# Sparse span one-hots in a graph layer: chunks interleaved in twos, built behind the tile one-hots, and group 0's windows taken two per gap

### What does this kernel compute?

```python
x: (6250, 256) f32; src, dst: (200000,) int32, dst sorted
agg   = segment_sum(x[src], dst, 6250)                     # (6250, 256)
h     = relu(agg @ W_rel + b_rel + x @ W_root)             # (6250, 512)
gates = h @ W_ih.T + b_ih + b_hh;  i, f, g, o = split(gates, 4)
c     = sigmoid(i) * tanh(g)
out   = layernorm(x + (sigmoid(o) * tanh(c)) @ W_fc + b_fc)
```

### What does the change do?

It does three things. The two one-hot buffers of a span step, which held 4 chunks interleaved element by element (so that one chunk's columns stood 8 bytes apart), hold 2 x 2 chunks: two pairs, and within a pair the chunks interleaved (columns 4 bytes apart). VectorE builds the span one-hots of a gap straight behind that gap's tile one-hots, ahead of the normalising, the high-half addition and the cell products of the gap. And the windows are spread otherwise: group 0 takes two in each gap (8, 8 and 6 in turns 0 to 2), so its products fall in turns 3 and 4 and its dense turn is turn 5; group 1 takes one a gap over turns 6 to 11 (two in the last gap), with the products in turns 12 and 13 and its dense turn 14. (Before, its first gap of each turn took two, and its dense turn was 15.) Two small moves come with it: the normalising of the group two back goes from gap 0 to gap 1, and the store of it from behind gap 1 to behind gap 2 on ScalarE.

```diff
@@ -18,7 +18,7 @@
 WINDOWS = DENSE * GROUP_WINDOWS
 SPANS = DENSE * GN // SN
 EARLY_WINDOWS = 3
-SLOTS = (2, 1, 1, 1)
+FIRST_SLOTS, SLOTS = (2, 2, 2, 2), (1, 1, 1, 1)
 SRC_HI = -(-N_NODES // P)
 SCOLS = SN * SRC_HI
 WCOLS = WN * SRC_HI
@@ -26,6 +26,7 @@
 X_BATCHES = SRC_HI // X_BATCH
 CHUNK = P
 QC = 4
+PQ = QC // 2
 CHUNKS = -(-N_EDGES // CHUNK)
 STEPS = -(-CHUNKS // QC)
 CHUNK_COLS = STEPS * QC + QC
@@ -78,7 +79,7 @@
     for k in range(DENSE):
         past = (k + 1) * GROUP_WINDOWS
         while w < past:
-            wins = list(SLOTS)
+            wins = list(SLOTS if k > 0 else FIRST_SLOTS)
             while sum(wins) > past - w:
                 wins[wins.index(max(wins))] -= 1
             if past - w - sum(wins) == 1:
@@ -139,7 +140,7 @@
             return ctx.enter_context(nc.semaphore(name))
 
         iota_f = sb("iota_f", [P, P])
-        iota_h = sb("iota_h", [P, SCOLS, QC], f16)
+        iota_h = sb("iota_h", [P, SCOLS, 2], f16)
         tile_first = sb("tile_first", [P, TILES])
         span_key = sb("span_key", [P, SPANS])
         ident = sb("ident", [P, P])
@@ -155,10 +156,10 @@
         rows = sb("rows", [P, RING * QC, D_ROW], f32r)
         onehot = sb("onehot", [P, HOTS * QC, TN + 1], f32r)
         rel = sb("rel", [P, PAIRS, QC], f16)
-        hot_lo = sb("hot_lo", [P, PAIRS, P, QC], f16)
-        hot_key = sb("hot_key", [P, PAIRS, SCOLS, QC], f16)
+        hot_lo = sb("hot_lo", [P, PAIRS, PQ, P, 2], f16)
+        hot_key = sb("hot_key", [P, PAIRS, PQ, SCOLS, 2], f16)
         adj = sb("adj", [P, SRC_HI, GN])
-        xs = hot_key[:, :, :, :].rearrange("p s k c -> p (s k c)")[:, 0:2 * X_BATCH * D_IN].bitcast(f32).rearrange("p (b d) -> p b d", b=X_BATCH)
+        xs = hot_key[:, :, :, :, :].rearrange("p s q k c -> p (s q k c)")[:, 0:2 * X_BATCH * D_IN].bitcast(f32).rearrange("p (b d) -> p b d", b=X_BATCH)
         agg_n = sb("agg_n", [TN, 2, D_IN])
         x_t = sb("x_t", [P, KI, GN])
         x_n = sb("x_n", [TN, 2, D_IN])
@@ -318,7 +319,7 @@
                 g.iota(nodes[:, :], pattern=[[unit, SPANS]], base=base, channel_multiplier=0, **imprecise).then_inc(const_made, 1)
             g.memset(ones[:, :], 1.0).then_inc(const_made, 1)
             g.iota(iota_f[:, :], pattern=[[1, P]], base=0, channel_multiplier=0, **imprecise).then_inc(const_made, 1)
-            g.iota(iota_h[:, :, :], pattern=[[1, SCOLS], [0, QC]], base=0, channel_multiplier=0, **imprecise).then_inc(const_made, 1)
+            g.iota(iota_h[:, :, :], pattern=[[1, SCOLS], [0, 2]], base=0, channel_multiplier=0, **imprecise).then_inc(const_made, 1)
             g.memset(zero_bf[:, :], 0.0).then_inc(const_made, 1)
             g.memset(ident[:, :], 0.0).then_inc(const_made, 1)
             pool.wait_ge(const_made, 10)
@@ -396,7 +397,7 @@
                             half = pe.snap(s % PAIRS, min_val=0, max_val=PAIRS - 1)
                             pe.wait_ge(pairs_ready, s + 1)
                             for j in range(QC):
-                                last = mm(o, hot_lo[:, ds(half, 1), :, j].squeeze(1), hot_key[:, ds(half, 1), :, j].squeeze(1), start=False, stop=False)
+                                last = mm(o, hot_lo[:, ds(half, 1), j // 2, :, j % 2].squeeze(1), hot_key[:, ds(half, 1), j // 2, :, j % 2].squeeze(1), start=False, stop=False)
                             last.then_inc(pairs_summed, 1)
                         pe.reg_add(pair_0, pair_0, n)
                     marker(bank[:, 0:WCOLS]).then_inc(win_done, 1)
@@ -644,7 +645,7 @@
                         node += wins[j] * WN
                     if j + 1 < len(batches):
                         load_batch(k, batches[j + 1])
-                    if j == 1 and g2 is not None:
+                    if j == 2 and g2 is not None:
                         store(n - 2, g2)
                 sums_t(n, ps_win if dense else ps_tr)
                 relu(n)
@@ -811,11 +812,12 @@
                     dve.wait_ge(pairs_summed, s + 1)
                     v.tensor_scalar(rel[:, ds(half, 1), :].squeeze(1), key[:, ds(c, QC)], span_key[:, at:at + 1] if static else span_key[:, ds(at, 1)],
                                     None, ALU.subtract).then_inc(rel_made, 1)
-                    v.tensor_tensor(hot_lo[:, ds(half, 1), :, :].squeeze(1), iota_h[:, 0:P, :],
-                                    src_lo[:, ds(c, QC)].unsqueeze(1).to_broadcast([P, P, QC]), ALU.is_equal)
+                    v.tensor_tensor(hot_lo[:, ds(half, 1), :, :, :].squeeze(1), iota_h[:, 0:P, :].unsqueeze(1).to_broadcast([P, PQ, P, 2]),
+                                    src_lo[:, ds(c, QC)].rearrange("p (q c) -> p q c", c=2).unsqueeze(2).to_broadcast([P, PQ, P, 2]), ALU.is_equal)
                     dve.wait_ge(rel_made, s + 1)
-                    v.tensor_tensor(hot_key[:, ds(half, 1), :, :].squeeze(1), iota_h[:, :, :],
-                                    rel[:, ds(half, 1), :].to_broadcast([P, SCOLS, QC]), ALU.is_equal).then_inc(pairs_ready, 1)
+                    v.tensor_tensor(hot_key[:, ds(half, 1), :, :, :].squeeze(1), iota_h[:, :, :].unsqueeze(1).to_broadcast([P, PQ, SCOLS, 2]),
+                                    rel[:, ds(half, 1), :].squeeze(1).rearrange("p (q c) -> p q c", c=2).unsqueeze(2).to_broadcast([P, PQ, SCOLS, 2]),
+                                    ALU.is_equal).then_inc(pairs_ready, 1)
                 dve.reg_add(pair_0, pair_0, n)
 
             def visit(t, s, u, hot):
@@ -901,7 +903,8 @@
                 for j in range(KH):
                     if parts[j] is not None:
                         part_hots(t, *parts[j])
-                    if j == 0 and back >= 2:
+                    windows_at(w, wins, j)
+                    if j == 1 and back >= 2:
                         normalise(n - 2)
                     if j >= 1 and parts[j - 1] is not None and parts[j - 1][1] == 1:
                         add_high(t, parts[j - 1][0])
@@ -911,7 +914,6 @@
                         out_gate(n - 1, j - 2)
                     if j == KH - 1 and parts[j] is not None and parts[j][1] == 1:
                         add_high(t, parts[j][0])
-                    windows_at(w, wins, j)
                 if back >= 1:
                     cell_product(n - 1, 3)
                     out_gate(n - 1, 2)
```

### What does the profiler show before the change?

How to read it: one execution, slowest core, us unless ns; L and a number is a source line. 1 busy time by engine, 2 the same in 40 slices (tenths; PEclk the granted TensorE clock), 3 DMA queues, 4 the chain that set the end, 5 groups by cost and what they waited for, 6 DMA issues and landing times.

```text
span 1735.2 us, 28751 instructions
## 1 busy us (share of the span) xinstructions
PE 1435.9 (83%) x6194; PEld 1128.6 (65%) x6195; DVE 708.4 (41%) x1482; ACT 372.3 (21%) x697; POOL 1263.1 (73%) x1464
## 2 busy tenths in 40 slices
PE   0266557687787789899989889989999999999997
PEld 0133345364555568788777667678888877788886
DVE  8966325255262332213554554422233333333332
ACT  0000011021121221213323223222133222223333
POOL 3668778788787877777757787665763778778772
PEclk9996568798887899899989989999999999999999
DMA  8776676776677778887747667666764677777773
GB/s 272 276 240 183 197 203 192 200 207 187 198 207 199 215 208 270 244 254 218 201 145 216 201 198 216 175 212 213 246 193 120 201 220 213 217 216 214 214 219 90
DMA packets 135705, 360.45 MB, mean 208 GB/s; under 512 B 20207, under 2 KB 58636, under 8 KB 134006
## 3 DMA queue, kind: packets, MB, share of 16 engines
q0 software_dynamic: 91840, 301.01, 59.4%
q10 hardware_dynamic: 39864, 41.96, 7.7%
q1 hardware_dynamic: 3936, 16.62, 2.5%
HBM read 340.31 MB, written 19.20 MB: 207 GB/s over the span
## 4 chain that ended last, share of the span: by engine, by line
PE 34%; POOL 22%; DMA 19%; issue 13%; DVE 6%; DVEq 4%; ACT 1%; POOLq 1%; SPq 0%; ACTq 0%
POOL rows L352 21%; DMA rows<-x_parts,idx 17%; PE ps_blk L485 11%; PE ps_agg L424 6%; PE ps_win L412 4%; PE ps_y L493 3%; PE ps_blk L467 3%; PE ps_blk L472 3%; PE ps_win L399 2%; DMA hot_key<-in_xb 2%; DVEq L812 1%; POOL idx L338 1%; DVE hot_key L817 1%; DVEq L802 1%; DVE rows L694 1%
## 5 line engine op out<-in xcount | busy, mean ns | idle before, releaser
L352 POOL DMA_INDIRECT rows<-x_parts,idx x1148 | 1154.3, 1005 | 398.1 <-issue 320.9
L485 PE MATMUL ps_blk<-cell,wih_sb 128*128 128x250 f32 x2400 | 544.8, 384 | 2.2 <-issue 1.6
L424 PE MATMUL ps_agg<-rows,onehot 128*125 x1308 | 396.8, 454 | 144.6 <-SPq L309 127.0
L485 PEld LDWEIGHTS ps_blk<-cell,wih_sb 128*128 128x128 f32 x2400 | 461.8, 195 | 71.4 <-issue 12.8
L424 PEld LDWEIGHTS ps_agg<-rows,onehot 128*125 128x125 f32 x1308 | 265.3, 209 | 238.4 <-issue 183.9
L825 DVE SCALAR_TENSOR_TENSOR onehot<-iota_f,tile_first,dst_u 128x500 f32 x327 | 242.1, 742 | 328.2 <-PE ps_agg L424 224.5
L613 ACT ACTIVATE cell<-ps_blk,bg_sb 128x250 f32<-128x250 f32 x300 | 140.5, 469 | 526.6 <-PE ps_blk L485 526.6
L399 PE MATMUL ps_win<-hot_key,hot_lo 128*128 x516 | 127.9, 397 | 67.4 <-DVE hot_key L817 60.7
L399 PEld LDWEIGHTS ps_win<-hot_key,hot_lo 128*128 x516 | 59.0, 115 | 126.1 <-issue 90.6
L812 DVE TENSOR_SCALAR rel<-key,span_key x163 | 42.2, 259 | 163.7 <-issue 128.4
L817 DVE TENSOR_TENSOR hot_key<-iota_h,rel 128x980 f16 x163 | 108.0, 663 | 0.1
(11 more groups left out here) (113 smaller groups left out, 744.5 us busy)
## 6 DMA issues: line engine op xcount, KB each, us to landing
rows<-x_parts,idx POOLq DMA_INDIRECT x1148, 3.7
hot_key<-in_xb ACTq DMA_DIRECT2D x14, 896.0 KB, 7.2
x_t<-in_xT ACTq DMA_DIRECT2D x25, 250.0 KB, 3.7
x_n<-in_x ACTq DMA_DIRECT2D x25, 250.0 KB
out<-y ACTq DMA_DIRECT2D x25, 250.0 KB
x_parts<-rows SPq DMA_DIRECT2D x6, 1024.0 KB, 4.7
rows<-in_x ACTq DMA_DIRECT2D x8, 512.0 KB, 10.6
x_parts<-wih_sb SPq DMA_DIRECT2D x2, 1024.0 KB, 3.8
```

Of the source, the lines that this page charges most:

```text
L352: g.indirect_dma_start(rows_f[:, k * QC + j, :], None, x_parts, bass.IndirectOffsetOnAxis(ap=idx[:, k, j:j + 1], axis=0)).then_inc(landed[ ...
L424: ins = mm(o, onehot[:, hot * QC + j, 0:TN], rows[:, ds(slot + j, 1), :].squeeze(1), start=(first and j == 0), stop=False)
L485: last = mm(o, wih_sb[:, k, col:col + P], h_t[:, k, :], start=(k == 0), stop=(k == KH - 1))
```

### How fast was the old version?

| what | value |
|---|---|
| time, median of 3 | 1732.85 us (1732.84 to 1735.09) |
| the profiled execution's own time | 1737.03 us |
| span of the profiled execution | 1735.2 us |
| PE (TensorE matmul) busy | 1435.9 us, 83% |
| POOL (GpSimd) busy | 1263.1 us, 73% |
| DVE (VectorE) busy | 708.4 us, 41% |
| ACT (ScalarE) busy | 372.3 us, 21% |

### What did the forecast say?

Gathers bound the kernel to about 700 us, TensorE to about 1250 us. Matmuls 15 us, waits 12 us and the moved dense turn, capped at some 50 us by GpSimd, were taken as 36 us off: 1697 us, range 1678 to 1722.

### What happened to the run time?

The edit saved 1.8% of the run time.

| | before | new |
|---|---|---|
| time, median | 1732.84 us (1727.88 to 1735.09, 4 runs) | 1701.51 us (1700.89 to 1705.36, 4 runs) |
| ratio | | 0.9822, 95% interval 0.9802 to 0.9842 |
| span of the profiled execution | 1735.2 us | 1703.5 us |

The account below looks back on a forecast made before the run.

Parts of the forecast that it names:

- the frame: Whole kernel: gathers bound it to about 700 us, TensorE from 700 to about 1250 us; behind that nothing changes.
- the move of the dense turn: Group 0's dense turn, gates and half its product move before 700 us, more than enough to bring GpSimd to its ceiling.
- the price of the span matmuls: Some 200 span matmuls behind 700 us start closer than 0.24 us with columns 4 bytes apart: up to 25 us, say 15.
- the step on VectorE's order: TensorE's 14.9 us of waits for the first gap's second window mostly vanish, with one window and earlier one-hots: 12 us.
- the sum of its terms: GpSimd at 79% instead of 67% busy caps the whole saving at some 50 us; not all comes, 36 us off.
- The 15 us between 800 and 900 us: GpSimd at 79% busy instead of 67% saves about 15 us between 800 and 900 us.
- the 30 us between 1100 and 1300 us: GpSimd back at its ceiling saves 30 us between 1100 and 1300 us.
- The first half of the risk that was named: VectorE compares runs of two fp16 elements slower than runs of four; part of the way to 1750 us; slower 0.08.
- The other half: Two windows a gap hold up TensorE and, through the ring, gathers in turns 0 to 2; part of 1750 us.

### Why was the prediction right, and which of its terms missed?

The forecast was 36 us off (1697 us, 1678 to 1722); measured were 31 us (1701.51 us). The gain has two main causes, of about equal size: the new spread of the windows, 14 us, and VectorE's new order, 13 us. Of the steps that the forecast was built from, the frame and the move of the dense turn held; the price of the span matmuls failed, and the step on VectorE's order came out at its size by luck.

**The frame was right: the gathers cap the kernel, and the gain is where TensorE holds them up.** Where nothing holds it up, GpSimd begins some 38 gathers of 128 rows in 50 us, one each 1.3 us. Before, it fell to 25 from 850 to 900 us, in the turn behind the dense turn of group 0 (TensorE sums only 28 chunks in each of these two turns, from 783 to 873 us, so the ring fills and GpSimd has to wait), and to 31, 28, 33 and 20 in the slices from 1150 to 1350 us, around the products and the dense turn of group 1. In the new kernel the first hole is gone (37), and the second is 50 us sooner and costs less (31, 33, 30, 31 from 1100 to 1300 us, then 38: from 1100 to 1350 us 163 gathers, against 149). The times at which TensorE begins the last layer in a turn, read from both traces, say it in another way:

```
                        turn 12     turn 16     last
before                  1125.9      1334.2      1722.7
new                     1125.7      1301.0      1691.4
```

By turn 12 the new kernel has done a first half of group 1's product more, in the same time. The room for it is time in which TensorE waited for gathered rows: 107.0 us from 100 to 700 us before, 73.1 us in the new kernel. By turn 16 both have done the same work, and the new one is 33 us ahead; the turns behind go at the rate of the gathers in both, and 31 us are left at the end.

**The first main cause is the spread of the windows, 14 us.** With the new spread alone the kernel took 1720.4 us beside 1736.64 of the kernel before on the same chip (ratio 0.9919, 0.9896 to 0.9942), and with all but the spread 1718.88 (0.9902, beside 0.9822 of the whole change), so it is worth 14 us from both sides, give or take 4 us and 7 us. The dense turn and half a product of group 0 go where TensorE waits. Its waits for gathered rows from 100 to 700 us (total, times, longest), before and then with the new spread alone; with all but the spread they are 110.8 us:

```profile
PE ps_agg L424 <- SPq L309: 107.0, 35, 5.9
```

```profile
PE ps_agg L424 <- SPq L309: 67.6, 22, 6.3
```

The hole in GpSimd's row at 850 us is filled whenever the spread is there and open whenever it is not: GpSimd was busy 39.95 of the 50 us with the spread alone, and 28.08 with all but the spread. The second hole was not filled by anything. From 1100 to 1350 us GpSimd began 149 gathers before, 163 with the spread alone and 158 with all but the spread. The prediction let the sum of its terms reach up to 50 us, capped by GpSimd's row. The 15 us between 800 and 900 us came; the 30 us between 1100 and 1300 us did not come as thought, for GpSimd stayed at 65% there, and what was won is the 50 us after. And it left out a cost: with two windows a gap in turns 0 to 2 GpSimd began 141 gathers from 200 to 400 us, against 148 before, which is 9 us.

**The second main cause is VectorE's order, 13 us; the prediction had 12 us here, and the agreement is luck.** With the old order put back into the new kernel (with the old places of the normalising and the store) it took 1718.01 us beside 1736.64 (ratio 0.9896, against 0.9822). With the four-chunk layout the order is worth 14 us (0.9919 against 0.9836), with the old spread and the two-chunk layout 17 us (0.9998 against 0.9902), each give or take 6 to 8 us. So the order has its share in every setting. But the prediction's reason was that TensorE's waits for the second window's one-hots would mostly vanish behind 700 us, and it gave the 12 us to the spread and the order together. They did vanish: 17.2 us of waits for `hot_key` between 700 and 1250 us became none. With the new spread alone, though, and VectorE's order as before, they were down to 2.4 us already (total, times, longest):

```profile
PE ps_tr L399 <- DVE hot_key L817: 1.3, 1, 1.3
PE ps_win L399 <- DVE hot_key L817: 1.1, 3, 0.4
```

In the new kernel with the old order they were 6.8 us. So these waits cannot be the 13 us of the order. What the traces show, in one profiled execution each, is where a part of it lies. From the last layer of turn 16, about 1300 us, to the last one of all there is no window left, and with the new spread that stretch took 396.2 us with the old order and 390.4 with the new one (395.3 and 389.8 with the four-chunk layout): some 6 us that no span one-hot can have saved. There the normalising no longer stands between the first two tile one-hots of a turn. With only the normalising and the store put back, and the span one-hots still early, the kernel took 1710.45 us beside 1732.09 (ratio 0.9860, 0.9833 to 0.9886), half way, and that stretch 392.9 us. VectorE's wait in the 340 us from 1340 us on bears on it: in the kernel with VectorE's old order, and then in the new one, it waited for ScalarE's square root so long:

```profile
DVE r L879 <- ACT std L623: 16.3, 7, 2.4
```

```profile
DVE r L879 <- ACT std L623: 5.4, 1, 5.4
```

Fewer waits, but how much of them reaches the end is argued, not shown. That the order is worth 13 us is shown; by which of its parts, and by which wait, stays open.

**The step that failed is the price of the span matmuls: 15 us were expected, and 0 to 2 came.** The rate itself came behind 700 us: the matmuls start 0.11 us apart instead of 0.22 (the 0.24 us that the prediction started from had the tail of the last one in it). What was wrong is that time taken from TensorE where it is 93% busy counts. With the two-chunk layout alone the kernel took 1732.12 us beside 1732.09 (ratio 0.9998, 0.9983 to 1.0012), and with all of the change but the layout 0.9836, beside 0.9822, whose intervals leave room for up to some 10 us in the new setting. With the layout alone TensorE was busy 11.9 us less between 700 and 1250 us, and its waits grew by 12.5 us: 6.6 more for the next pair's one-hots, 3.7 more for gathers and 4.7 more ahead of the gathered sums for nothing shown, less 3.0 for the loads of x. Two other limits stood right behind it. VectorE makes a pair of one-hot buffers in 0.26 + 0.53 + 0.66 = 1.45 us in the mean (`rel`, `hot_lo` and `hot_key`), where TensorE now needs 0.45 us for its four matmuls. And in the kernel before GpSimd began 36 to 38 gathers, of 38 at its full rate, in six of the eight slices of 50 us from 700 to 1100 us. The prediction counted a saving on an engine, then the cap, and did not ask which wait would end last when the saving is made.

The Trainium skill (SBUF — State Buffer, "Door 1: The DMA port swizzle") says that SBUF has 16-byte cachelines and that two or more hits in a line give full bandwidth. By that the old layout, two columns of a chunk in every 16 bytes, should have been at the full rate already; the traces disagree, at 0.22 us for a matmul of 245 columns 8 bytes apart and 0.11 us for one of columns 4 bytes apart, both at the full clock, and the measurement decides. Both operands of the matmul changed their step at once, so which of them sets the time is not shown.

**The first half of the risk that was named did not come.** The way to 1750 us was that VectorE compares runs of two elements more slowly. The compare into `hot_key` had a median of 662 ns with runs of four and 662 ns with runs of two:

```profile
L817 DVE TENSOR_TENSOR hot_key<-iota_h,rel x163: 654/662/705, 70.7 to 1122.1; 128x980 f16 x163
```

```profile
L818 DVE TENSOR_TENSOR hot_key<-iota_h,rel x163: 653/662/696, 70.8 to 1040.6; 128x980 f16 x163
```

The Trainium skill (VectorE: DVE Perf Modes, "Mode 2×_1P — pack two bf16 into one 32-bit read") asks for a 16-bit type, a step of one and 4-byte alignment for two results at a time. The trace fits that as far as it goes: with runs of two neighbouring elements 980 elements take the same 662 ns as with runs of four. The other half, that two windows a gap slow the gathers in turns 0 to 2, came in a small size: the 7 gathers, or 9 us, from 200 to 400 us.

The parts nearly add up: 14 us (spread) + 13 us (VectorE's order) + 2 us (layout), each taken out of the new kernel by itself, are 29 us of the 31 measured. With the uncertainty of each, some 7 us, the sum shows no more than that nothing large is missing.

### What carries over to other kernels?

When one engine feeds another at a fixed rate, look at the feeder's row in slices, not at its share: in this kernel every slice below its ceiling was lost time, and the remedy is to move the consumer's heavy work that needs no feed (here a dense turn and a product) into a stretch in which the consumer waits. A saving on the consumer is worth something only if no other wait ends right behind the one removed; try it alone before it is counted. The order of work in a queue that feeds two others can be worth as much as the placing of the heavy work (13 us here), and a wait that vanishes is no proof of what it was worth: here most of it had gone without the new order.

### What did the runs show of the hardware that was not expected?

- A matmul of 245 fp16 columns started 0.22 us behind the last one with columns 8 bytes apart and 0.11 us with columns 4 bytes apart, as fast as with contiguous ones. That is at the full granted clock (2.4 GHz). Where the granted clock was half (1.2 GHz) the two were 0.22 and 0.20 us: with columns 8 bytes apart the time did not depend on the clock at all, and the new layout saved hardly anything there.
- GpSimd's gathers went slower while VectorE worked more. From 200 to 400 us, without and with the change (issue of gathers: count, busy us, mean ns, idle before):

```profile
L352 POOL DMA_INDIRECT rows<-x_parts,idx x149 | 151.9, 1020 | 40.2 <-issue 29.3 <-POOL idx L338 6.0 <-SPq L309 4.9
L338 POOL COPY idx<-src_sb 128x4 int32 x37 | 9.6, 260 | 0.2
```

```profile
L353 POOL DMA_INDIRECT rows<-x_parts,idx x141 | 147.6, 1047 | 41.1 <-issue 33.2 <-POOL idx L339 5.4 <-SPq L310 2.4
L339 POOL COPY idx<-src_sb 128x4 int32 x36 | 11.7, 324 | 0.2
```

VectorE was busy 78.7 us of the 200 before and 99.2 us with the change. An issue took 1047 ns instead of 1020, the copy of four columns of indices 324 ns instead of 260, and seven gathers fewer were begun (the rows also count one that reaches in from outside). The longer issues and copies make up 6 of the 9 us. Another 3.3 us are one gap at 386 us, in which GpSimd most likely waited for TensorE to free the ring, though the profile puts such gaps down to "issue". Two of them, the first in the kernel before and the second in the new one:

```profile
884.15 0.97 POOL L352 DMA_INDIRECT rows<-x_parts,idx  x1 [13.85 <-issue]
```

```profile
388.98 1.05 POOL L353 DMA_INDIRECT rows<-x_parts,idx  x1 [3.29 <-issue]
```

The first ends 2.3 us after TensorE, which was busy with windows and the last layer of a turn, began its next gathered sums (at 881.86 us), and so does the second (at 386.70 us): that it is the ring is read from this, not shown by a run. In the whole run of the new kernel only 1.8 us of GpSimd's waits stand under TensorE's name, so that name alone does not tell when the ring held GpSimd up. From 150 us on in the kernel before, an issue that overlapped a tile one-hot build of VectorE took 1.10 us in the mean (237 of them) and one that did not 0.98 us. That the two are linked by a shared resource is an inference; no run here took one away from the other.
